# Attention of a vision tower: two images side by side on 128 partitions, queries padded with zeros to 128 weight columns

## The chip, the core and the metric

The kernel runs as one program on one core of a Trainium2 chip. What counts is the device time of one execution, in microseconds (us), as the median of several runs. The engines of the core are called TensorE (PE in the rows, with PEld for its weight loads), VectorE (DVE), ScalarE (ACT), GpSimd (POOL) and SyncE (SP), which here only issues DMAs.

## What is computed

Three stages run one behind the other. A state-space tokenizer turns the input into 64 images of 64 tokens with 512 channels. A class token is put in front of each image (65 tokens), and a layer of attention follows; then comes a mixture-of-experts layer on all 64 x 65 tokens. The change concerns the attention stage and what is handed to it. In the reference that stage is:

```python
h = jnp.concatenate([jnp.broadcast_to(cls_tok, (h.shape[0], 1, h.shape[2])), h], axis=1)
...
def proj(W, bias):
    y = jnp.einsum('bsd,ed->bse', x, W) + bias
    return y.reshape(b, s, H, DK).transpose(0, 2, 1, 3)
Q, K, V = (proj(Wq, bq), proj(Wk, bk), proj(Wv, bv))
scores = jnp.einsum('bhqd,bhkd->bhqk', Q, K) / scale
causal = jnp.triu(jnp.ones((s, s), dtype=bool), k=1)
scores = jnp.where(causal[None, None], -jnp.inf, scores)
attn = jax.nn.softmax(scores, axis=-1)
ctx = jnp.einsum('bhqk,bhkd->bhqd', attn, V)
ctx = ctx.transpose(0, 2, 1, 3).reshape(b, s, d)
out = jnp.einsum('bsd,ed->bse', ctx, Wo) + bo
```

Its input x is the layer norm of h, its result is added to h, and there are 16 heads of 32 channels. The mask is causal, so the class token (position 0) attends to itself alone: its output is the same for all images, and so are its key and its value.

## The kernel before

`attention_phase` works on 16 quads of four images (QB = 4, S = 65, T = 260 token columns). A quad is loaded as [65 tokens, 4 images, 512], normed, and turned (kind `xt`) so that channels lie on the partitions. The projections `q`, `k`, `v` and `wo` are made as hi/lo pairs of fp16: three products each for 4 x 4 blocks of the weight, 48 matmuls with 260 moving columns a kind and quad (L868), the weight block being stationary. Values and outputs come out with channels on the partitions and are turned back to token rows (`vt`, `ot`: L874, L880); the contexts are turned the other way (`ct`, L857).

The inner loop goes over the images b of a quad. For one image TensorE adds the causal mask by an identity matmul (L905, four banks), multiplies the queries with the block-diagonal keys `k_diag`, 4 heads a bank, in fp32 (L908), turns the 16 heads' probabilities one by one (L915), and multiplies each head's probabilities with its values (L926, 16 matmuls with 32 moving columns). One fp32 matmul that isn't a transpose is two records in the trace. Between these steps TensorE's program holds projections and turns of other quads, listed in SLOTS as A0 to B3: v of the next quad with ct of the last beside image 0, wo and vt beside image 1, k and ot beside image 2, q and xt beside image 3.

VectorE takes the maxima and subtracts them (L800, L802), ScalarE takes the exponential (L722), both copy the turned probabilities (L725, L808), and VectorE sums, takes reciprocals and scales the context (L806, L821, L825). GpSimd makes `k_diag` for the next image (L679) and the power -0.5 of the layer norm. Each engine runs its own program in order; semaphores tie them. `run_quads` writes quad 0 and quads 13 to 15 out and runs quads 1 to 12 in a hardware loop of six turns with two quads each.

## Time and profile before

| | us |
|---|---|
| three runs: median (lowest to highest) | 3384.27 (3377.47 to 3388.61) |
| the profiled execution: its time, and its span | 3373.67, 3371.9 |
| TensorE, VectorE, ScalarE, GpSimd busy in the span | 3213.0, 1739.6, 954.0, 198.4 |
| attention stage, first DMA to last store's issue | 426.14 to 1286.44 |

A stretch of 84.3 us is one of the 40 slices of the page. In the rows below, a group line reads: line, engine, operation, output and inputs, shapes, count, then busy us and mean ns of one, then idle time ahead of it and what ended it. A timeline row gives the start and the time from the first start to the last end of the merged instructions. Matmuls overlap in their pipeline, so what one costs in a dense row of them is the distance from start to start, not its own length. The granted clock is 1.00 where TensorE runs at 2.4 GHz throughout, and 0.5 at 1.2 GHz.

### The profile page before, as it was taken

The page shows a single profiled execution, that of the slowest core. Times are in us where ns is not written, and L with a number is a line of the kernel's source. Part 1 is how long each engine was busy: PE and PEld are TensorE (multiplying, and loading weights), DVE is VectorE, ACT ScalarE, POOL GpSimd, SP SyncE. Part 2 cuts the span into 40 slices and gives each one's busy share as a digit, 9 for nine tenths or more (in the row PEclk, how much of TensorE's full clock was granted, in tenths as well). Part 3 has the DMA queues.
Part 4 walks back from the last instruction along what each step waited for, and adds up shares of the span by engine and source line. Part 5 has one row for each costly group of instructions (what it writes and reads, how often), then busy time and mean ns, then how long its engine had stood idle before and what let it go on. Part 6 is the DMA issues. An engine that isn't in the chain of part 4 may idle for free.

```text
span 3371.9 us, 77353 instructions
## 1 busy us (share of the span) xinstructions
PE 3213.0 (95%) x33780; PEld 3060.6 (91%) x33780; DVE 1739.6 (52%) x3381; ACT 954.0 (28%) x1877; POOL 198.4 (6%) x137
## 2 busy tenths in 40 slices
PE   7999879999999987999999999999999999999999
PEld 6999858888888876999999999999999999999999
DVE  5666447666676754544444444444444444444443
ACT  4455313333333323322222222222222222222222
POOL 1100011111111110000000000000000000000000
PEclk9999979999999987999999999999999999999999
DMA  1221011111111112200000000000000000000000
GB/s 52 57 58 45 17 42 39 52 28 51 52 33 46 46 33 89 65 9 17 12 17 17 7 17 12 17 17 12 11 17 12 17 17 7 17 12 17 17 7 11
DMA packets 52026, 94.33 MB, mean 28 GB/s; under 512 B 11724, under 2 KB 20749, under 8 KB 50669
## 3 DMA queue, kind: packets, MB, share of 16 engines
q1 hardware_dynamic: 51693, 89.02, 9.6%
q8 instruction: 315, 5.16, 0.6%
q14 instruction: 18, 0.15, 0.0%
HBM read 63.58 MB, written 25.56 MB: 26 GB/s over the span
## 4 chain that ended last, share of the span: by engine, by line
PE 58%; DVE 1%; issue 1%; ACT 0%; DMA 0%; SPq 0%; POOL 0%; DVEq 0%; POOLq 0%
PE ps_ffn L1379 19%; PE ps_ffn L1381 19%; PE ps_ffn L1380 19%; DVE f_rest_lo L1225 1%; PE ps_ffn L1488 1%; PE ps_ffn L1438 0%; PE ps_ffn L1478 0%; PE ps_ffn L1451 0%; PE ps_ffn L1450 0%; PE ps_ffn L1449 0%; DVE f_y L1312 0%; ACT f_y_hi L1166 0%; DVE f_gate L1305 0%; DMA f_select<-in_select 0%; DVE f_y_lo L1314 0%
## 5 line engine op out<-in xcount | busy, mean ns | idle before, releaser
L1379 PE MATMUL ps_ffn<-f_x_hi,arena 128*128 128x208 f16 x1600 | 407.6, 255 | 35.9 <-issue 35.4
L1381 PE MATMUL ps_ffn<-f_x_hi,arena 128*128 128x208 f16 x1600 | 407.7, 255 | 0.0
L1380 PE MATMUL ps_ffn<-f_x_lo,arena 128*128 128x208 f16 x1600 | 407.6, 255 | 0.0
L1166 ACT ACTIVATE f_y_hi<-f_y 128x416 f16<-128x416 f32 x280 | 154.0, 550 | 669.8 <-DVE f_y L1312 669.8
L1381 PE MATMUL ps_ffn<-f_am_hi,arena 128*128 128x208 f16 x1280 | 323.8, 253 | 3.4 <-issue 3.2
L1379 PE MATMUL ps_ffn<-f_am_hi,arena 128*128 128x208 f16 x1280 | 324.2, 253 | 0.9 <-DVE f_am_lo L1298 0.9
L1380 PE MATMUL ps_ffn<-f_am_lo,arena 128*128 128x208 f16 x1280 | 324.1, 253 | 0.0
L1312 DVE SCALAR_TENSOR_TENSOR f_y<-ps_ffn,f_gate 128x416 f32<-128x416 f32 x280 | 165.5, 591 | 301.3 <-PE ps_ffn L1381 238.7
L1305 DVE TENSOR_TENSOR f_gate<-f_gate,f_weight 128x416 f32<-128x416 f32 x280 | 164.8, 588 | 268.2 <-ACT f_gate L1163 265.0
L1379 PE MATMUL ps_ffn<-f_sum_hi,f_rest_hi 128*128 128x208 f16 x1120 | 283.1, 253 | 0.0
L1381 PE MATMUL ps_ffn<-f_sum_hi,f_rest_lo 128*128 128x208 f16 x1120 | 282.9, 253 | 0.0
L1380 PE MATMUL ps_ffn<-f_sum_lo,f_rest_hi 128*128 128x208 f16 x1120 | 282.8, 253 | 0.0
L1314 DVE TENSOR_TENSOR f_y_lo<-f_y,f_y_hi 128x416 f16<-128x416 f32 x280 | 165.8, 592 | 172.3 <-ACT f_y_hi L1166 172.3
L1379 PE MATMUL ps_ffn<-f_x_hi,f_rest_hi 128*128 128x208 f16 x960 | 242.5, 253 | 1.1 <-ACT f_gate L1163 1.1
L1381 PE MATMUL ps_ffn<-f_x_hi,f_rest_lo 128*128 128x208 f16 x960 | 242.5, 253 | 0.0
L1379 PE MATMUL ps_ffn<-f_am_hi,f_rest_hi 128*128 128x208 f16 x960 | 242.5, 253 | 0.0
L1380 PE MATMUL ps_ffn<-f_x_lo,f_rest_hi 128*128 128x208 f16 x960 | 242.5, 253 | 0.0
L1380 PE MATMUL ps_ffn<-f_am_lo,f_rest_hi 128*128 128x208 f16 x960 | 242.5, 253 | 0.0
L1381 PE MATMUL ps_ffn<-f_am_hi,f_rest_lo 128*128 128x208 f16 x960 | 242.5, 253 | 0.0
L1163 ACT ACTIVATE f_gate<-ps_ffn 128x416 f32<-128x416 f32 x280 | 143.2, 511 | 336.1 <-PE ps_ffn L1381 333.7
L868 PE MATMUL ps_attn<-b_x_hi,attn_hi 128*128 128x260 f16 x768 | 214.5, 279 | 1.1 <-DVE b_x_lo L743 1.1
L868 PE MATMUL ps_attn<-b_x_hi,attn_lo 128*128 128x260 f16 x768 | 213.0, 277 | 0.0
(233 smaller groups left out, 8069.7 us busy)
## 6 DMA issues: line engine op xcount, KB each, us to landing
f_stage<-in_w_ffn SPq DMA_DIRECT2D x20, 448.0 KB, 4.7
b_rows<-tokens SPq DMA_DIRECT2D x16, 520.0 KB
resid<-tokens SPq DMA_DIRECT2D x16, 520.0 KB
mixed<-resid SPq DMA_DIRECT2D x16, 520.0 KB
f_rows<-mixed SPq DMA_DIRECT2D x20, 416.0 KB
f_resid<-mixed SPq DMA_DIRECT2D x20, 416.0 KB
out<-f_resid SPq DMA_DIRECT2D x20, 416.0 KB
b_stage<-in_w_ffn SPq DMA_DIRECT2D x16, 513.0 KB, 3.8
```

What stands on the lines that cost most here:

```text
L868: last = mm(out[:, 0:T], a[:, m, k, j * P:(j + 1) * P], x[:, k], start=k == 0 and i == 0, stop=k == KT - 1 and i == 2)
L1163: cp(gate[:], bank(2 * par), ACT.Silu, scale=W_UNSCALE).then_inc(S["silu"], 1)
L1166: cp(y_hi[:, par, slot], src, ACT.Copy).then_inc(S["yhi"], 1)
L1225: stt(lo, stage[:, c % STAGES, 0:width], W_SCALE, hi, ALU.mult, ALU.subtract).then_inc(S["wlo"], 1)
L1305: tt(gate[:], gate[:], weight[:, slot].unsqueeze(1).broadcast_to([P, 2, T]), ALU.mult).then_inc(S["scaled"], 1)
L1312: stt(dst, bank(2 * par + 1), W_UNSCALE, gate[:], ALU.mult, ALU.mult).then_inc(S["y"], 1)
L1314: tt(y_lo[:, par, slot], dst, y_hi[:, par, slot], ALU.subtract).then_inc(S["ylo"], 1)
L1379: mm(out_ap, hi, x, start=start, stop=False, skip_group_check=skip)
L1380: mm(out_ap, hi, xl, start=False, stop=False, skip_group_check=skip)
L1381: return mm(out_ap, lo, x, start=False, stop=stop, skip_group_check=skip)
L1488: last = nc.tensor.transpose(ps[0:TR, DOWN + u, k * P:(k + 1) * P], o_t[:, k, u * TR:(u + 1) * TR], eye32[:])
```

## The change

Two images now share the partitions: a pair p is 2 x 64 tokens on 128 partitions, without the class token, whose query, key and value are the same for all images and are worked out once ahead of the loop. The 64 images are 32 pairs, two of them a quad (T = 256). The scores of a pair are one tile of 128 queries x 260 keys (4 heads x 65) a bank: the matmul's stationary operand is `q_pad`, 128 columns, of which 64 hold an image's queries and the other 64 zeros, and the two images' products are added up in the same bank. Turning the probabilities takes one 128 x 128 transpose for two heads. The context matmul takes two heads at once against a block-diagonal `v_rows` (128 partitions x 64 columns, zeros off the diagonal), once for each image, which writes to partitions 0 to 63 or 64 to 127. The class key's part of the context is added by VectorE from a product that GpSimd makes. Values and outputs are computed with the tokens as stationary operand and the weight as moving one (512 columns), so that they come out as token rows; the biases of values and outputs are folded into one row that GpSimd adds to the residual. The helpers that planned the slots are gone, and the order is written out.

```diff
+    IMAGES, S, D = mixed.shape
+    KEYS = S - 1
...
+    PAIRS = IMAGES // 2
+    QUADS = PAIRS // 2
+    T = 2 * P
+    SPAN = G * S
+    HP = HEADS // 2
...
+        q_pad = sb("q_pad", [P, 2, KT, 2, T], F32)
...
+        k_diag = sb("k_diag", [P, 2, KT, G, S], F32)
+        v_rows = sb("v_rows", [P, 2, 2, HP, 2 * DK], F32)
...
+        shifted = sb("shifted", [P, KT, G, S], F32)
+        probs = sb("probs", [P, HEADS, KEYS], F32)
...
+        probs_t = sb("probs_t", [P, HP, P], F32)
...
+        SCORES, CTX, TURN, QK, ROWS = 0, 4, 5, 6, 7
...
+                nc.gpsimd.memset(minus_half[:], -0.5)
+                nc.gpsimd.memset(q_pad[:], 0.0)
+                nc.gpsimd.memset(v_rows[:], 0.0).then_inc(s_ones, 1)
...
+                        keys = k_t[:, par, :, at:at + KEYS].unsqueeze(2).broadcast_to([P, KT, G, KEYS])
+                        mine = own_head[:].unsqueeze(1).unsqueeze(3).broadcast_to([P, KT, G, KEYS])
+                        nc.gpsimd.tensor_tensor(k_diag[:, i, :, :, 1:S], keys, mine, ALU.mult).then_inc(s_diag, 1)
...
+                def quad(q, par, prev, nxt, nxt2, nxt3):
...
+                        if r == 0 or nxt:
+                            pool.wait_ge(s_scores, p + 1)
+                            if r:
+                                pool.wait_ge(s_qk, q * 4 + 6)
+                            key_blocks(1 - par if r else par, 1 - r)
+                        pool.wait_ge(s_exp, p + 1)
+                        nc.gpsimd.tensor_tensor(cls_part[:], cls_prob[:].unsqueeze(2).broadcast_to([P, HEADS, DK]),
+                                                v_cls[:], ALU.mult).then_inc(s_part_cls, 1)
+                        pool.wait_ge(s_resid[r], q * 16 + 16)
+                        nc.gpsimd.tensor_tensor(resid[:, r], resid[:, r], out_bias[:], ALU.add).then_inc(s_biased, 1)
+                        if r and nxt3:
+                            root(q + 4)
...
+                        src = src.rearrange("p (b i s) -> p b i s", b=2, i=2)
+                        for i in range(2):
+                            last = cp(q_pad[:, par, j, :, i * 3 * KEYS:i * 3 * KEYS + KEYS], src[:, :, i], ACT.Identity,
+                                      bias=bias[:, 0, j:j + 1], scale=W_UNSCALE)
+                    last.then_inc(s_qk, 1)
...
+                    act.wait_ge(s_vu, p + 1)
+                    for i in range(2):
+                        src = ps[i * KEYS:(i + 1) * KEYS, bank].rearrange("p (c g d) -> p c g d", g=2, d=DK)
+                        for g in range(2):
+                            last = cp(v_rows[g * KEYS:(g + 1) * KEYS, par, i, :, g * DK:(g + 1) * DK], src[:, :, g],
+                                      ACT.Copy, scale=W_UNSCALE)
+                    last.then_inc(s_v, 1)
...
+                        if prev or r:
+                            context_high(p - 1)
+                        act.wait_ge(s_shift, p + 1)
+                        wide = shifted[:].rearrange("p t g k -> p (t g) k")
+                        cp(probs[:], wide[:, :, 1:S], ACT.Exp, scale=DK ** -0.5)
+                        cp(cls_prob[:], wide[:, :, 0], ACT.Exp, scale=DK ** -0.5).then_inc(s_exp, 1)
+                        if nxt:
+                            qk_copy(2 * r, q * 4 + 4 + 2 * r, 1 - par, QK)
+                        act.wait_ge(s_pt, p + 1)
+                        cp(probs_t[:, 0:4], blocks4(SCORES), ACT.Copy).then_inc(s_pt_act, 1)
+                        if r == 0 or nxt:
+                            v_copy(p + 1, 1 - r, ROWS)
+                        if nxt:
+                            qk_copy(2 * r + 1, q * 4 + 5 + 2 * r, 1 - par, QK)
+                        if nxt2:
+                            x_high(p + 5, par, r, ROWS)
+                        if r:
                             act.wait_ge(s_part, q * 16 + 16)
+                            cp(f_hi[:, bass.ds(q * PART, PART)], stage[:], ACT.Copy, scale=W_SCALE).then_inc(s_fhi, 1)
...
+                        tt(shifted[:], scores, top[:].unsqueeze(3).broadcast_to([P, KT, G, S]),
+                           ALU.subtract).then_inc(s_shift, 1)
+                        if prev or r:
+                            context_low(p - 1)
+                        if r == 0 and nxt2:
+                            ln_rows(q + 3)
...
+                        dve.wait_ge(s_ctx, p + 1)
+                        tt(context[:], ps[:, CTX].rearrange("p (h d) -> p h d", d=DK), cls_part[:],
+                           ALU.add).then_inc(s_ctx_sum, 1)
+                        dve.wait_ge(s_ctx_sum, p + 1)
+                        dve.wait_ge(s_recip, p + 1)
+                        tt(context[:], context[:], recip[:].unsqueeze(2).broadcast_to([P, HEADS, DK]),
+                           ALU.mult).then_inc(s_norm, 1)
+                        if prev or r:
+                            add_rows(p - 1, 1 - r)
+                        if nxt2:
+                            x_low(p + 5, par, r, ROWS)
...
+                def row_product(bank, hi, lo, m):
+                    for k in range(KT):
+                        for i, (x, w) in enumerate(((hi, w_hi), (hi, w_lo), (lo, w_hi))):
+                            last = mm(ps[:, bank], x[:, k], w[:, m, k], start=k == 0 and i == 0,
+                                      stop=k == KT - 1 and i == 2)
+                    return last
+                def values(par, half, bank):
+                    at = slice(half * P, half * P + P)
+                    return row_product(bank, x_hi[:, par, :, at], x_lo[:, par, :, at], 2)
...
+                    turn_x(1, 0, ROWS)
+                    turn_x(3, 0, 0)
+                    turn_x(4, 1, 1)
+                    pe.wait_ge(s_xlo, 1)
+                    values(1, 0, 2).then_inc(s_vcls, 1)
...
+                    pe.wait_ge(s_xlo, 3)
+                    for u in range(4):
+                        qk(u, 0, 4 + u)
+                    values(0, 0, 0).then_inc(s_vu, 1)
+                    pe.wait_ge(s_vcls_act, 1)
+                    turn_rows(v_cls[:], 1).then_inc(s_cct, 1)
+                    pe.wait_ge(s_bvlo, 1)
+                    row_product(2, bv_hi, bv_lo, 3).then_inc(s_bo, 1)
+                    pe.wait_ge(s_cclo, 1)
+                    pe.wait_ge(s_kcls_dve, 1)
+                    row_product(3, c_hi, c_lo, 3).then_inc(s_cwo, 1)
...
+                def quad(q, par, prev, nxt, nxt2, nxt3):
+                    for r in range(2):
+                        p = q * 2 + r
+                        if prev or r:
+                            pe.wait_ge(s_pt_act, p)
+                            pe.wait_ge(s_pt_dve, p)
                         for t in range(KT):
+                            mm(ps[:, SCORES + t, 0:SPAN], eye_bf[:], causal[:], start=True, stop=False)
...
+                        pe.wait_ge(s_diag, p * 2 + 2)
                         for t in range(KT):
+                            for i in range(2):
+                                last = mm(ps[:, SCORES + t, 0:SPAN], q_pad[:, par, t, r, i * P:(i + 1) * P],
+                                          k_diag[:, i, t].rearrange("p g k -> p (g k)"), start=False, stop=i == 1)
...
+                        if prev or r:
+                            if prev:
+                                pe.wait_ge(s_added, p - 1)
+                            turn_context(p - 1)
+                        if nxt:
+                            pe.wait_ge(s_qk, q * 4 + 4 + 2 * r)
+                            if r == 0:
+                                pe.wait_ge(s_xlo, p + 5)
+                            qk(2 * r, 1 - par, QK)
+                        if r == 0 or nxt:
+                            if prev or r:
+                                if nxt2 or (nxt and r == 0):
+                                    pe.wait_ge(s_xlo, p + 5)
+                                else:
+                                    pe.wait_ge(s_v, p + 1)
+                            values(1 - par if r else par, 1 - r, ROWS).then_inc(s_vu, 1)
+                        pe.wait_ge(s_exp, p + 1)
+                        for h in range(HP):
+                            last = nc.tensor.transpose(ps[:, SCORES + h // 4, h % 4 * P:h % 4 * P + P],
+                                                       probs[:, 2 * h:2 * h + 2].rearrange("p h k -> p (h k)"), eye32[:])
...
+                        if nxt:
+                            pe.wait_ge(s_qk, q * 4 + 5 + 2 * r)
+                            qk(2 * r + 1, 1 - par, QK)
+                        pe.wait_ge(s_pt_act, p + 1)
+                        pe.wait_ge(s_pt_dve, p + 1)
+                        pe.wait_ge(s_v, p + 1)
+                        for h in range(HP):
+                            for i in range(2):
+                                at = slice(i * KEYS, i * KEYS + KEYS)
+                                last = mm(ps[at, CTX, h * 2 * DK:(h + 1) * 2 * DK], probs_t[:, h, at], v_rows[:, r, i, h],
+                                          start=True, stop=True)
...
+                        if prev or r:
+                            output(p - 1)
+                        if nxt2:
+                            pe.wait_ge(s_v, p + 2)
+                            turn_x(p + 7, r, ROWS)
...
-        causal = sb("causal", [S, KT * S], BF16)
+        causal = sb("causal", [P, SPAN], BF16)
-    mask = np.where(np.arange(65)[None, :] > np.arange(65)[:, None], -1e30, 0.0).astype(ml_dtypes.bfloat16)
+    mask = np.where(np.arange(65)[None, :] > np.arange(1, 65)[:, None], -1e30, 0.0).astype(ml_dtypes.bfloat16)
-        "cls_rows": np.broadcast_to(a["cls_tok"].reshape(1, 512), (64, 512)),
+        "cls_rows": np.broadcast_to(a["cls_tok"].reshape(1, 512), (128, 512)),
-        "eye_bf": np.eye(65).astype(ml_dtypes.bfloat16),
-        "causal": np.tile(mask, (1, 4)),
+        "eye_bf": np.eye(128).astype(ml_dtypes.bfloat16),
+        "causal": np.tile(mask, (2, 4)),
```

How the order moves, on TensorE in the hardware loop: ahead of an image's scores stand, before, the end of a projection, one of the turns, the contexts of the last image and the mask. (Sizes are output partitions x columns; `b_eye` is the identity, `attn_hi` and `attn_lo` the weights.)

```order
L868 MATMUL ps_attn<-b_x_hi,attn_hi 128x260
L868 MATMUL ps_attn<-b_x_lo,attn_hi 128x260
L868 MATMUL ps_attn<-b_x_hi,attn_lo 128x260
L857 MATMUL ps_attn<-b_eye,context 128x65 x4
L926 MATMUL ps_attn<-v_rows,probs_t 65x32 x16
L905 MATMUL ps_attn<-causal,b_eye_bf 65x260 x4
L908 MATMUL ps_attn<-k_diag,q_t 65x260 x4
```

The same place in the changed kernel: the end of a q or k projection, the contexts of a pair, the output projection of the pair before (12 of the 512-wide matmuls in all), one turn of token rows, the mask, the scores, and the turn of the last pair's contexts.

```order
L924 MATMUL ps_attn<-b_x_hi,attn_hi 128x256
L924 MATMUL ps_attn<-b_x_lo,attn_hi 128x256
L924 MATMUL ps_attn<-b_x_hi,attn_lo 128x256
L1033 MATMUL ps_attn<-v_rows,probs_t 64x64 x16
L932 MATMUL ps_attn<-attn_hi,c_hi 128x512
L932 MATMUL ps_attn<-attn_lo,c_hi 128x512
L932 MATMUL ps_attn<-attn_hi,c_lo 128x512
...
L914 MATMUL ps_attn<-b_eye,b_normed 128x128 x4
...
L994 MATMUL ps_attn<-causal,b_eye_bf 128x260 x4
...
L1000 MATMUL ps_attn<-k_diag,q_pad 128x260 x8
...
L943 MATMUL ps_attn<-b_eye,context 128x128 x4
```

What moved: an image's 16 context matmuls with 32 columns became a pair's 16 with 64 columns and 64 output partitions, the 4 score matmuls with 65 output rows became 8 with 128, and the 512-wide products stand where 260-wide ones and a turn stood.

On VectorE, the rows of one image before (image 0 of the loop's first quad; the turned probabilities are copied in between):

```order
L800 TENSOR_REDUCE top<-ps_attn 65x16
L802 TENSOR_TENSOR probs<-ps_attn,top 65x1040
...
L806 TENSOR_REDUCE sums<-probs 65x16
L808 COPY probs_t<-ps_attn 65x520
...
L821 RECIPROCAL recip<-sums 65x16
L825 TENSOR_TENSOR context<-ps_attn,recip 65x512
```

and of one pair now (the first of a quad):

```order
L865 TENSOR_REDUCE top<-ps_attn 128x16
L867 TENSOR_TENSOR shifted<-ps_attn,top 128x1040
L853 TENSOR_TENSOR c_lo<-ps_attn,c_hi 128x512
...
L820 TENSOR_SCALAR b_normed<-b_rows,b_mean,b_rstd 128x512 x2
L874 TENSOR_REDUCE sums<-probs 128x16
L876 COPY probs_t<-ps_attn 128x512
...
L878 TENSOR_TENSOR sums<-sums,cls_prob 128x16
...
L880 RECIPROCAL recip<-sums 128x16
L885 TENSOR_TENSOR context<-ps_attn,cls_part 128x512
L889 TENSOR_TENSOR context<-context,recip 128x512
L858 SCALAR_TENSOR_TENSOR resid<-ps_attn,resid 128x512
```

What moved: the same passes serve two images, the layer norm's rows stand between the maxima and the sums, and the context takes two passes, the first of which adds GpSimd's `cls_part`.

## Rows read from the trace of the kernel before

**Rows 1.** Windows of the attention stage: us; busy time of each engine; granted clock, DMA.

```profile
426.10:463.40 37.30, 23.20 (x192) 19.79 (x192) 15.89 (x42) 8.37 (x20) 4.05 (x4) 0.74 0.29 75
463.40:519.20 55.80, 49.33 (x416) 40.97 (x416) 29.66 (x46) 14.12 (x25) 8.73 (x5) 0.82 0.00 1
519.20:1121.30 602.10, 582.23 (x5956) 503.54 (x5955) 419.68 (x673) 202.87 (x396) 104.79 (x60) 0.97 0.17 44
1121.30:1218.50 97.20, 95.45 (x980) 83.03 (x979) 64.10 (x95) 32.70 (x62) 16.46 (x9) 0.98 0.17 45
1218.50:1286.40 67.90, 52.00 (x403) 43.57 (x401) 30.97 (x42) 14.19 (x25) 5.78 (x3) 0.75 0.07 17
```

**Rows 2.** Timeline of TensorE, two images of the loop: start, us, instruction.

```profile
846.39 0.61 PE L905 MATMUL ps_attn<-causal,b_eye_bf 65*65 65x260 bf16 x4
846.84 1.92 PE L908 MATMUL ps_attn<-k_diag,q_t 128*65 128x260 f32 x8
848.60 0.27 PE L868 MATMUL ps_attn<-b_x_hi,attn_hi 128*128 128x260 f16 x1
...
853.47 1.11 PE L915 MATMUL ps_attn<-b_eye,probs 65*65 65x65 f32 x16
854.42 0.60 PE L880 MATMUL ps_attn<-b_eye,o_t 128*65 128x128 f32 x4
854.86 0.27 PE L868 MATMUL ps_attn<-b_x_hi,attn_hi 128*128 128x260 f16 x1
...
856.62 2.03 PE L926 MATMUL ps_attn<-v_rows,probs_t 65*65 65x32 f32 x32
858.49 0.61 PE L905 MATMUL ps_attn<-causal,b_eye_bf 65*65 65x260 bf16 x4
```

**Rows 3.** Timeline of TensorE around one loop end.

```profile
821.15 1.05 PE L905 MATMUL ps_attn<-causal,b_eye_bf 65*65 65x260 bf16 x4 [3.40 <-issue]
821.99 3.17 PE L908 MATMUL ps_attn<-k_diag,q_t 128*65 128x260 f32 x8
825.00 0.27 PE L868 MATMUL ps_attn<-b_x_hi,attn_hi 128*128 128x260 f16 x1
```

**Rows 4.** Groups by form, 880 to 1080 us: busy, mean ns, idle before.

```profile
L679 POOL TENSOR_TENSOR k_diag<-k_t,own_head 128x1040 f32<-128x1040 f32 x16 | 30.9, 1932 | 132.8 <-PE ps_attn L908 132.8
...
L800 DVE TENSOR_REDUCE top<-ps_attn 65x16 f32<-65x1040 f32 x16 | 19.8, 1237 | 24.3 <-PE ps_attn L908 24.3
L802 DVE TENSOR_TENSOR probs<-ps_attn,top 65x1040 f32<-65x1040 f32 x16 | 19.8, 1237 | 0.6
...
L722 ACT ACTIVATE probs<-probs 65x1040 f32<-65x1040 f32 x16 | 16.9, 1057 | 0.0
...
L825 DVE TENSOR_TENSOR context<-ps_attn,recip 65x512 f32<-65x512 f32 x16 | 11.0, 686 | 0.5
```

**Rows 5.** Timeline of TensorE: other shapes, from the stages before and behind.

```profile
113.02 3.68 PE L437 MATMUL ps_tok<-read_t,wide 128*128 128x64 f32 x32
...
144.62 0.38 PE L410 MATMUL ps_tok<-two_eye,eye 128*128 128x512 f16 x1
144.84 1.95 PE L412 MATMUL ps_tok<-minus_back,inv 128*128 128x128 f32 x16
...
1409.27 0.25 PE L1380 MATMUL ps_ffn<-f_sum_lo,f_rest_hi 128*128 128x208 f16 x1
1409.36 0.25 PE L1381 MATMUL ps_ffn<-f_sum_hi,f_rest_lo 128*128 128x208 f16 x1
1409.54 0.70 PE L1478 MATMUL ps_ffn<-f_route_hi,f_select 32*128 32x208 f16 x6
```

**Rows 6.** Timeline of the stage's start.

```profile
437.64 0.34 SPq L641 DMA_DIRECT2D b_rows<-tokens  x1
...
437.76 1.97 PE L850 MATMUL ps_attn<-b_eye,b_normed 65*128 65x65 f32 x16 [25.31 <-DVE b_normed L784]
...
442.27 2.47 DVE L763 BATCH_NORM_STATS2 b_stats<-b_rows 65x6 f32<-65x512 f32 x4 [1.60 <-DMA b_rows<-tokens]
```

More of the change, by code:

```diff
@@ L929, in _, with turn_x, qk @@
-                run_quads(pe, prologue, quad, lambda: fill(whole(FINISH), 0, True))
+                def turn_x(ready, half, bank):
+                    pe.wait_ge(s_normed, ready)
+                    for k in range(KT):
+                        last = nc.tensor.transpose(ps[:, bank, k * P:k * P + P], normed[:, half, k * P:k * P + P], eye32[:])
+                    last.then_inc(s_xt, 1)
+                def qk(u, par, bank):
+                    m = 1 if u < 2 else 0
+                    for a in range(2):
+                        j = u % 2 * 2 + a
+                        for k in range(KT):
+                            for i, (w, x) in enumerate(((w_hi, x_hi), (w_hi, x_lo), (w_lo, x_hi))):
+                                last = mm(ps[:, bank, a * T:a * T + T], w[:, m, k, j * P:(j + 1) * P], x[:, par, k],
+                                          start=a == 0 and k == 0 and i == 0, stop=a == 1 and k == KT - 1 and i == 2)
+                    last.then_inc(s_qku, 1)
@@ L932, in expert_phase, with epilogue @@
+                def epilogue():
+                    pe.wait_ge(s_added, PAIRS - 1)
+                    turn_context(PAIRS - 1)
+                    output(PAIRS - 1)
+                run_quads(pe, prologue, quad, epilogue)
 def expert_phase(nc, weights, ready_pair, consts, mixed, out):
```

603 lines of the change are left out of this document (275 added, 328 removed).

## The prediction

> **What bounds the stage now.** I read the windows first, since the change touches one of three stages and leaves the others' instructions alone [rows 1]. The five stretches are the stage's start, quad 0, the loop (quads 1 to 12), quads 13 and 14, and quad 15 with the drain; together 860.3 us, a quarter of the span. In the loop TensorE is busy for 582 of 602 us, VectorE for 420, ScalarE for 203 and GpSimd for 105. So TensorE's instruction stream is the bound, and the timeline says what each piece of it costs. I take distances from start to start [rows 2]: mask 0.45 us, an image's scores 1.76 (8 records, 0.22 each), its 16 turned probabilities 0.95 (0.059 each), a turn of four 128-column transposes 0.44 (0.11 each), 12 projection matmuls (1.76 - 0.44) / 12 = 0.11 each, contexts 1.87 (32 records, 0.058 each).
>
> A quad by these prices: 192 projection matmuls 21.3; xt and ct, 32 narrow transposes at 0.059, 1.9; vt and ot, eight turns, 3.5; four times mask, scores, turned probabilities and contexts, 4 x 5.03 = 20.1. The sum is 46.8 us. The loop's 602.1 us less its ends, over 12, is to be compared: at a loop end TensorE stands idle for 3.40 us and then runs at about half speed, mask and scores taking 825.00 - 821.15 = 3.85 us where they take 2.21 [rows 2, 3], so an end costs 3.4 + 1.6 = 5.0 us. There are five between six turns: (602.1 - 25) / 12 = 48.1 us a quad. The prices explain 97%, and 1.3 us a quad is left for small waits.
>
> **What a pair costs on TensorE after the change.** Mask, same columns: 0.45. Scores: 8 matmuls of 260 columns, 16 records at 0.22: 3.52. The padding costs no columns; a pair streams what two images streamed, and a wider stationary operand is hidden as long as its load is shorter than 0.22 us. An fp32 record with 128 weight columns and only 64 moving ones takes at most 3.68 / 32 = 0.115 us, load included [rows 5], so it is hidden. Contexts of the last pair turned: 0.44. Two units of q or k, 48 matmuls of 256 columns, 0.109 each by columns: 5.23. Values, 12 matmuls of 512 columns: such a matmul took 144.84 - 144.62 = 0.22 us [rows 5], so 2.6. Turned probabilities: 8 transposes at 0.11, 0.88. Contexts: 32 records with 64 weight columns and 64 moving ones; nothing of the kind is in the trace. The nearest are 65 weight columns at 0.058 us and 128 weight columns at 0.115, so I take 0.058, 1.87 us, and come back to it. Output: 2.6. One turn of token rows: 0.44. Sum 18.0, a quad 36.1, against 46.8: **10.7 us less a quad**. It comes from the context matmuls (7.5 to 3.7), the turned probabilities (3.8 to 1.8), the turns of v and o that are gone (3.5), the mask (1.8 to 0.9), the 4 class columns (0.5) and the other turns (0.2).
>
> **Whether the other engines keep up.** A pass takes as long on 128 partitions as on 65, since it goes by elements a partition; the prices are in [rows 4]. From the end of a pair's scores: maxima 1.24, subtraction 1.24, exponential 1.06, an allowance of 0.6 for the small exponential of the class column and the signals: 4.1 us until TensorE may turn probabilities. Meanwhile it has the contexts' turn, one q or k unit and the values, 0.44 + 2.6 + 2.6 = 5.6 us. Margin 1.5 us. The copies of the turned probabilities (0.7) and ScalarE's copies lie under the next unit (2.6 us). After the contexts VectorE makes two passes of 0.69 before they can be turned, which stands behind output, turn, mask and scores (7 us). VectorE's list is about 8.2 us a pair, 10.6 with its share of layer norm and weight work; ScalarE's about 7; GpSimd's two key blocks at 1.9, the class product and the bias about 1 each, 5.8. All are far below 18. On SyncE a weight part's load now stands ahead of a store, but both have a quad's time.
>
> **The ends of the stage.** *Start.* Now the class rows are loaded and normed first, and the load of token rows waits until that norm has freed the buffer. A reload took 442.27 - 437.64 = 4.6 us, and from it to normed rows were some 5 us more; the second norm is ready about 9 to 10 us later than the first one was [rows 6]. TensorE's prologue is shorter by a turned set and by vt but has the class keys (48 matmuls bound by weight loads), the class values and two output products: 4 to 6 us more. I add 14 us to the 37.3 of [rows 1]. *Quad 0* takes 55.8 us, 7.7 above a loop quad, at a clock of 0.82. I take 10.7 off for work and 5 for half the excess. *Quads 13 and 14*: 2 x 10.7 = 21. *Quad 15 and drain*, 67.9 us at a clock of 0.75: little is left there to cover the softmax. The warm work falls from 34.5 us (quad 26.4, last context turn, output and output turn 8.1) to 25.2 (pairs 12.4 and 9.8, drain 3.0). Its waits fall from eight to five or so, and half-speed work in proportion, so I take 21 off.
>
> **Sum.** Loop -12 x 10.7 = -128, quads 13 and 14 -21, quad 0 -16, quad 15 and drain -21, start +14: -172 us. Loop ends stay as they are. The profiled execution took 3373.67 us, so it would take 3202; that execution lies 10.6 us under the median shown, by which it would be 3212. I write 3207. A measurement of this kernel tells 0.3%, some 10 us, from no change.
>
> **A rule weighed against the rows.** What is new is that context matmuls write to partitions 0 to 63 and 64 to 127 in turn. In this trace TensorE's one change of the array's shape shows as 1409.54 - 1409.36 = 0.18 us where the same matmul otherwise takes 0.09 [rows 5]: 0.09 us for going from 128 rows to 32. The sum holds nothing for it. The Trainium skill, TensorEngine Tiling (Array Packing), Key Properties, says that changing the tiling mode, and not merely the tile, drains TensorE. By that rule a pair pays twice, into the contexts and out of them, 0.2 us, 6 us in all; the trace agrees that a change of mode costs something, and shows nothing of a change of tile. The same title says there that different tiles load weights and multiply in parallel, by which the contexts could be cheaper than my price; that is a rival below.
>
> **Rivals.**
> *B, the two halves overlap.* If the load for one half of the columns runs beside the product of the other, a pair's contexts take half, 0.94 us less, 32 x 0.94 = 30 us: 3177. For it speaks that the two tiles are independent; against it that in [rows 2] 0.058 a record may be the price of issuing it. The rule of the last paragraph's end is this rival.
> *C, every change of half costs.* With the 0.09 us of [rows 5] at each of 16 matmuls, 1.45 us a pair, 46 us: 3253. For it speaks that row; against it that there the number of rows changed and here only the place.
> *D, the change makes the kernel slower.* Were every context record to wait until the one before had left the array, at its own length in a dense row (2.03 - 31 x 0.058 = 0.23 us), a pair would pay 32 x 0.17 = 5.5 us more, 176 us, and the gain would be just gone. The mechanism decides from 172 / 1024 = 0.17 us a record; with the half clock that such thin stretches can bring (as in [rows 3]) it would be 0.4 us a record, 350 us more, 3557. No row shows fp32 matmuls so spread out while nothing holds them back.
> *E, the softmax chain outgrows its cover.* The margin of 1.5 us goes if ScalarE or VectorE is late by more, for instance since the chain starts behind copies of the last pair. Each us a pair beyond it is 32 us: 3239 for one. Before, the chain was covered with less slack and the loop still ran at 97% busy.
>
> **Chances and range.** A, the sum as it stands (3190 to 3225): 0.62. B 0.10. C 0.17. E 0.07. D 0.04. The range holds A, B, C and part of E: 3172 to 3262; A's own is 3190 to 3225. Slower by over 0.3% only in D, and within 0.3% in a part of it too small to give more than 0.01; faster 0.95.
>
> **What would show it.** Right: a loop quad near 37.5 us, context records near 0.058 us apart, scores 3.5 us a pair, the maxima's wait for scores as VectorE's largest, no wait of TensorE for the exponential in the loop, first mask of the stage about 51 us after its first DMA. Wrong: gaps between the halves' matmuls (C, D), TensorE waiting for ScalarE's exponential or copies (E), a clock below 0.9 in the loop.

## The result, and the profile after

The changed kernel takes 3099.04 us (median of 4 runs, 3093.34 to 3101.81); the kernel before took 3381.76 in the runs beside it. The ratio is 0.916, 95% interval 0.9138 to 0.9182: 283 us less. 3207 was forecast, 3172 to 3262: the direction held, the size was forecast too small, and the time lies below the range.

The profiled execution takes 3101.81 us, its span 3100.0; the page says

```profile
span 3100.0 us, 70268 instructions
...
PE 2980.1 (96%) x30416; PEld 2799.8 (90%) x30416; DVE 1534.1 (49%) x3047; ACT 898.8 (29%) x1849; POOL 270.8 (9%) x206
```

The windows of the attention stage answer to [rows 1]: start, quad 0, the loop, quads 13 and 14, quad 15 with the drain (columns as there).

```profile
428.80:472.30 43.50, 27.47 (x216) 19.21 (x217) 16.03 (x45) 10.17 (x24) 11.50 (x10) 0.78 0.27 86
472.30:503.90 31.60, 31.58 (x264) 24.68 (x265) 19.95 (x39) 11.27 (x28) 13.76 (x10) 1.00 0.08 26
503.90:919.30 415.40, 415.40 (x3363) 316.13 (x3362) 261.36 (x409) 160.91 (x372) 154.40 (x108) 1.00 0.21 61
919.30:987.60 68.30, 68.30 (x554) 51.73 (x552) 36.77 (x47) 27.16 (x62) 24.27 (x16) 1.00 0.18 47
...
987.60:1027.90 40.30, 30.16 (x181) 18.62 (x179) 19.83 (x25) 7.68 (x14) 8.34 (x6) 0.83 0.18 46
```

In the loop TensorE is busy for the whole 415.40 us at a granted clock of 1.00: nothing but its own instruction stream binds there. A pair's mask stands every 17.31 us, a quad is 34.6 us where the forecast had 48.1 - 10.7 = 37.4.

The stretches, against the rows of before and the forecast:

| stretch | before | after | change | forecast |
|---|---|---|---|---|
| start | 37.3 | 43.5 | +6.2 | +14 |
| quad 0 | 55.8 | 31.6 | -24.2 | -16 |
| loop, 12 quads | 602.1 | 415.4 | -186.7 | -128 |
| quads 13, 14 | 97.2 | 68.3 | -28.9 | -21 |
| quad 15, drain | 67.9 | 40.3 | -27.6 | -21 |
| sum | 860.3 | 599.1 | -261.2 | -172 |

The two profiled spans are 271.9 us apart. Of the 10.7 us that the table leaves, 10.2 are in the expert stage, whose instructions the change leaves alone; it is taken up last.

The timeline of TensorE over one pair of the loop answers to [rows 2].

```profile
551.53 0.27 PE L924 MATMUL ps_attn<-b_x_hi,attn_lo 128*128 128x256 f16 x1
551.74 1.15 PE L1033 MATMUL ps_attn<-v_rows,probs_t 128*64 128x64 f32 x32
552.82 0.39 PE L932 MATMUL ps_attn<-attn_hi,c_hi 128*128 128x512 f16 x1
...
555.42 0.60 PE L914 MATMUL ps_attn<-b_eye,b_normed 128*128 128x128 f32 x4
555.86 0.61 PE L994 MATMUL ps_attn<-causal,b_eye_bf 128*128 128x260 bf16 x4
556.30 3.67 PE L1000 MATMUL ps_attn<-k_diag,q_pad 128*128 128x260 f32 x16
559.81 0.60 PE L943 MATMUL ps_attn<-b_eye,context 128*128 128x128 f32 x4
560.25 0.27 PE L924 MATMUL ps_attn<-b_x_hi,attn_hi 128*128 128x256 f16 x1
...
565.46 1.04 PE L1021 MATMUL ps_attn<-b_eye,probs 128*128 128x128 f32 x8
```

From start to start, scores take 559.81 - 556.30 = 3.51 us (forecast 3.52), mask, turn of contexts and turn of token rows 0.44 each, output 555.42 - 552.82 = 2.60. Contexts take 552.82 - 551.74 = 1.08 where 1.87 was forecast.

The loop's ends are gone. In before TensorE's waits (us in all, times, longest) in the loop's window were

```profile
PE ps_attn L905 <- issue: 17.1, 5, 3.5
PE ps_attn L850 <- DVE b_x_lo L743: 2.8, 12, 0.2
```

and of the DMA queues (packets, MB, share) q8, which brings instructions, had moved there

```profile
q8 instruction: 58, 0.95, 0.7%
```

58 packets, though a loop repeats the same code. The loop of after shows four, and no wait of TensorE at all:

```profile
q8 instruction: 4, 0.07, 0.1%
```

### The profile page after: what moved, and what is told of

Its sections match the earlier page's. It is cut to its first block, busy times and chain, and to the rows that moved or that the text cites. A ratio compares the mean times of both kernels' runs of the same rounds, so it can differ in the third digit from the quotient of the medians.

```text
span 3100.0 us, 70268 instructions
## 1 busy us (share of the span) xinstructions
PE 2980.1 (96%) x30416; PEld 2799.8 (90%) x30416; DVE 1534.1 (49%) x3047; ACT 898.8 (29%) x1849; POOL 270.8 (9%) x206
## 3 DMA queue, kind: packets, MB, share of 16 engines
q1 hardware_dynamic: 53377, 89.74, 10.2%
## 4 chain that ended last, share of the span: by engine, by line
PE 63%; DVE 1%; issue 1%; ACT 0%; DMA 0%; SPq 0%; POOL 0%; DVEq 0%; POOLq 0%
PE ps_ffn L1497 20%; PE ps_ffn L1498 20%; PE ps_ffn L1499 20%; DVE f_rest_lo L1343 1%; PE ps_ffn L1606 1%; PE ps_ffn L1556 0%; PE ps_ffn L1596 0%; PE ps_ffn L1568 0%; PE ps_ffn L1569 0%; PE ps_ffn L1567 0%; DVE f_y L1430 0%; ACT f_y_hi L1284 0%; DVE f_gate L1423 0%; DVE f_y_lo L1432 0%; DMA f_select<-in_select 0%
## 5 line engine op out<-in xcount | busy, mean ns | idle before, releaser
L1497 PEld LDWEIGHTS ps_ffn<-f_x_hi,arena 128*128 128x128 f16 x1600 | 157.6, 98 | 40.0 <-issue 39.0
L1498 PE MATMUL ps_ffn<-f_y_lo,arena 128*128 128x208 f16 x640 | 161.7, 253 | 0.0
```

The source lines that it names most:

```text
L1497: mm(out_ap, hi, x, start=start, stop=False, skip_group_check=skip)
L1498: mm(out_ap, hi, xl, start=False, stop=False, skip_group_check=skip)
```

## Experiments

All times are medians, beside runs of the kernel before of 3378.6 to 3382.2 us. "After" is 3099.04.

### Four quads in a turn

```diff
-            with eng.Fori(0, (QUADS - 4) // 2) as i:
-                quad(i * 2 + 1, 1, True, True, True, True)
-                quad(i * 2 + 2, 0, True, True, True, True)
+            with eng.Fori(0, (QUADS - 4) // 4) as i:
+                for j in range(4):
+                    quad(i * 4 + (j + 1), (j + 1) % 2, True, True, True, True)
```

> The changed kernel with its hardware loop of six turns of two quads written as three turns of four quads: same instructions, a loop body twice as long (some 2,240 TensorE records of matmul and weight load, where the kernel before has 2,000 and the changed one 1,120). Theory F (a loop's instructions are fetched again each turn unless the body is short enough to be held; the refetch behind the branch is what stalled the kernel before): instruction packets reappear in the loop, and its two loop ends show an idle TensorE of about 3.4 us without a releaser and half speed behind it, so 8 to 12 us slower. Theory G (loop ends vanished because long 512-wide matmuls stand ahead of the branch and cover it): no stall, no difference within 3 us.

3112.73 us, ratio 0.9201 (0.9186 to 0.9217). TensorE's waits in its loop (510 to 920 us), and the instruction queue there:

```profile
PE ps_attn L994 <- issue: 1.6, 2, 0.9
```

```profile
q8 instruction: 31, 0.51, 0.5%
```

The fetches are back, and so is an idle time at each of the two turns' ends, though of 0.8 us and not of 3.4. So the stall belongs to the length of a turn's body. TensorE's matmuls in one turn are 3363 / 6 = 560 in after (held), 5956 / 6 = 993 in before and twice 560, some 1120, here (fetched anew each turn). Quad 15 begins 1.9 us later, which the drain takes back; the 10.8 us by which the profiled span is longer are in the expert stage (last section).

### Contexts at the end of a pair

```diff
-                        for h in range(HP):
-                            for i in range(2):
-                                at = slice(i * KEYS, i * KEYS + KEYS)
-                                last = mm(ps[at, CTX, h * 2 * DK:(h + 1) * 2 * DK], probs_t[:, h, at], v_rows[:, r, i, h],
-                                          start=True, stop=True)
-                        last.then_inc(s_ctx, 1)
                         if prev or r:
                             output(p - 1)
                         if nxt2:
                             pe.wait_ge(s_v, p + 2)
                             turn_x(p + 7, r, ROWS)
+                        for h in range(HP):
+                            for i in range(2):
+                                at = slice(i * KEYS, i * KEYS + KEYS)
+                                last = mm(ps[at, CTX, h * 2 * DK:(h + 1) * 2 * DK], probs_t[:, h, at], v_rows[:, r, i, h],
+                                          start=True, stop=True)
+                        last.then_inc(s_ctx, 1)
```

> The changed kernel with a pair's 32 short context records moved behind the output projection and the turn, so that they stand last ahead of the loop's branch. Theory G (cover) wants loop ends of 3 us or more at the five turns, 15 to 30 us slower. Theory F (body held) wants no stall at the loop ends. Either way VectorE's context passes and the low half of x come about 3 us later in the pair; by the trace of the changed kernel they have 4 us of room, so no change or at most 1 us a pair (32 us) if the room is less, and that as a wait in each pair, not at loop ends.

3104.45 us, 0.9177 (0.9162 to 0.9192). No wait at a loop end and a period of 17.31 us throughout: with two quads a turn, what stands ahead of the jump makes no difference, so it is not the long matmuls there that removed the stalls.

### Both at once

The two edits above together.

> The kernel after with four quads in a turn of the loop (3112.7) and, in it, the contexts at the end of every pair (as in the version that measured 3104.5 with two quads a turn). In the four-quad version a loop end showed an idle 0.85 to 1.05 us of TensorE behind 3 us of long matmuls, in before 3.40 us behind context matmuls of 0.058 us each. If the price of a loop end is a fetch of fixed length that runs while TensorE works off what has already been issued to it, then short instructions ahead of the jump cover less of it: here about 1 us of contexts stands there in place of about 3 us of output and turn, so each of the two loop ends shows 2 to 3.5 us idle. If what stands ahead of the jump does not matter: 0.85 to 1.05 us again. In the time this is 2 to 5 us beside 3113, hardly to be told; the rows of the loop ends decide.

3120.14 us, 0.9224 (0.9208 to 0.9239). The waits in its loop, and the timeline behind one end of a turn:

```profile
PE ps_attn L994 <- issue: 6.2, 2, 3.2
```

```profile
645.84 0.60 PE L994 MATMUL ps_attn<-causal,b_eye_bf 128*128 128x260 bf16 x4 [2.99 <-issue]
646.28 5.36 PE L1000 MATMUL ps_attn<-k_diag,q_pad 128*128 128x260 f32 x16
651.48 0.60 PE L943 MATMUL ps_attn<-b_eye,context 128*128 128x128 f32 x4
```

The idle time is 3.1 us an end, near the 3.4 of before [rows 3]. Beside the four-quad version this shows that what stands ahead of the jump sets its size: behind about 3 us of long matmuls 0.8 us of it is left, behind 1 us of short ones 3.1. The masks on either side of this end are 20.37 us apart and the next two 18.98, instead of 17.31, so the end costs 4.7 us: 3.1 idle, and 1.6 of slower work behind it. The scores take 651.48 - 646.28 = 5.20 us there instead of 3.51, at a granted clock of 0.59 in the 4.2 us from the first mask on; in the four-quad version the clock stayed at 1.00 behind its 0.7 us of idle time at 642.6. Two ends at some 4.8 us instead of 1.0 are the 7 us by which this version is slower than the four-quad one, where 2 to 5 were expected.

### The kernel before, its loop written out

```diff
-            with eng.Fori(0, (QUADS - 4) // 2) as i:
+            for i in range((QUADS - 4) // 2):
```

> The kernel before, with the turns of its loop of quads written out one after another for every engine; nothing else differs. Theory F (the loop ends of before are the price of jumping back in a loop whose body is too large to be kept, so that its instructions are fetched anew): the idle 3.4 us at a turn's end and the slow stretch behind it go, five ends of 5.0 to 6.2 us, 25 to 31 us less than before: 3351 to 3357, and the first turned probabilities of the stage follow each other in even quads. Rival G (the ends are a wait of the schedule, such as SyncE's or a copy's, that comes round every second quad): they stay, 3382 within 10. Rival: straight instructions must be fetched all the same, so the idle time is spread over the quads and the sum stays, 3375 to 3382.

3340.80 us, 0.9888 (0.9859 to 0.9918), 38 us less than before. The window of the same 12 quads, beside 602.10 in [rows 1], and TensorE's waits in it:

```profile
527.00:1098.20 571.20, 568.42 (x5955) 496.82 (x5953) 419.16 (x673) 202.93 (x396) 104.79 (x60) 1.00 0.17 46
```

```profile
PE ps_attn L850 <- DVE b_x_lo L743: 2.8, 12, 0.2
```

The five ends cost 602.1 - 571.2 = 30.9 us, 6.2 each, and nothing takes their place: straight code is fetched too (47 packets in this window), but ahead of its use. A quad of before is 571.2 / 12 = 47.6 us. By the profiled spans the whole difference is 31.6 us: besides the ends the expert stage is 9.9 us shorter, and quad 0 6.9 longer at a clock of 0.73 (0.82 before); which of the two comes again in other executions is open, and the medians differ by 38.

### The halves one after the other

```diff
-                        for h in range(HP):
-                            for i in range(2):
+                        for i in range(2):
+                            for h in range(HP):
                                 at = slice(i * KEYS, i * KEYS + KEYS)
```

> The changed kernel with the context matmuls of image 0 (output partitions 0 to 63) for all eight head pairs first, then those of image 1 (64 to 127), instead of in turn. Theory B (the weight load for one half of the columns runs beside the product of the other half): without the alternation the records go back to 0.058 us each, contexts cost 1.87 us a pair instead of 0.90, +0.97 x 32 = 31 us. Rival (a 64-column load is simply cheaper, or matmuls of this size are issued at 0.028 us anyway): no difference within 3 us.

3127.38 us, 0.9244 (0.9228 to 0.9261): 28 us more. The same 32 records; only their order is changed:

```profile
574.92 1.90 PE L1033 MATMUL ps_attn<-v_rows,probs_t 128*64 128x64 f32 x32
576.75 0.39 PE L932 MATMUL ps_attn<-attn_hi,c_hi 128*128 128x512 f16 x1
```

Contexts take 1.83 us instead of 1.08, and a pair 18.05 instead of 17.31. Matmuls that write to the two halves of the columns in turn overlap; those that follow each other in one half don't, and cost the 0.058 us each of [rows 2]. 32 pairs x 0.74 = 24 of the 28 us.

### Queries without their zeros

```diff
-        q_pad = sb("q_pad", [P, 2, KT, 2, T], F32)
+        q_t = sb("q_t", [P, 2, KT, T], F32)
...
-                                last = mm(ps[:, SCORES + t, 0:SPAN], q_pad[:, par, t, r, i * P:(i + 1) * P],
-                                          k_diag[:, i, t].rearrange("p g k -> p (g k)"), start=False, stop=i == 1)
+                                at = r * P + i * KEYS
+                                last = mm(ps[i * KEYS:(i + 1) * KEYS, SCORES + t, 0:SPAN], q_t[:, par, t, at:at + KEYS],
+                                          k_diag[:, i, t].rearrange("p g k -> p (g k)"), start=False, stop=True)
```

> The changed kernel without the padding: the score matmuls take an image's 64 queries as 64 weight columns and write partitions 0 to 63 or 64 to 127 in turn; ScalarE copies queries as it copies keys, and the memset of the padded tile is gone. Theory B, carried over: the two halves stream at the same time, 16 records of 0.22 us take half, 1.76 us less a pair, 56 us faster; the softmax chain loses nothing of its cover, as it starts behind the scores. Rival P (with 260 moving columns the moving operand's stream is what limits, and it isn't shared): scores stay at 3.5 us, within 5 us of the changed kernel, or up to 0.1 us a pair slower for the change of tiling.

3053.01 us, 0.9032 (0.9019 to 0.9046), and 3055.91, 0.9042 (0.9029 to 0.9055), when it was run again:

> The unpadded version once more, unchanged, beside the one above on the same chip, since the difference of 6 us to be told is 0.2%: 3053 within 5.

ScalarE now copies the queries as it copies the keys, and the padded tile need not be cleared. 46 us less than after, where 56 were expected. Its timeline:

```profile
562.87 0.61 PE L988 MATMUL ps_attn<-causal,b_eye_bf 128*128 128x260 bf16 x4
563.41 1.97 PE L995 MATMUL ps_attn<-k_diag,q_t 128*64 128x260 f32 x16
565.31 0.66 PE L937 MATMUL ps_attn<-b_eye,context 128*128 128x128 f32 x4
```

The scores' 16 records take 1.90 us instead of 3.51: two of 0.22 run side by side. The first stands 0.54 behind the mask, where full width has 0.44, so going into the halves costs 0.10. A pair takes 15.85 us, 1.46 less, and not the 1.76 of the expectation: 1.61 less in the scores, and some 0.15 more for going in and out. The padding is what forgoes this.

### A longer softmax chain

```diff
+                        for i in range(1):
+                            nc.vector.tensor_reduce(spare[:, r, i], scores, AX.X, ALU.max)
                         nc.vector.tensor_reduce(top[:], scores, AX.X, ALU.max).then_inc(s_top, 1)
```

> The kernel after, with the maxima of every pair computed twice on VectorE (one more pass of 1.24 us over the scores, into a tile that nobody reads, ahead of the pass that counts), so the softmax chain is 1.24 us longer in each of 32 pairs. In the trace of after the exponentials are ready about 1.8 us before TensorE comes to turn them (563.7 against 565.5). If TensorE's own instruction stream alone binds the loop: pair period 17.31 as it was, 0 to 4 us more in all, from quad 15, where the chain is open: 3099 to 3104. If the chain binds (rival E of the prediction, or a loop bound by a ring through VectorE): 32 x 1.24 = 40 us more, 3139.

3104.55 us, 0.9187 (0.9161 to 0.9213), pair period 17.31, no wait in the loop; of the 5.5 us more, 3.9 stand in quad 15, whose two masks are 17.45 us apart instead of 13.54. With `range(3)`:

> The kernel after, with three more such passes, 3.72 us more in each pair's softmax chain, 1.9 us past the margin of 1.8. Expected if the margin is what it seems: pair period 17.31 + 1.9 = 19.2 in the loop, and TensorE waits for the exponentials; 30 x 1.9 + 2 x 3.7 = 64 us more, 3163. If VectorE has so much room that the schedule absorbs it: 3099 within 10. If the chain already binds: 32 x 3.72 = 119 more, 3218.

3168.31 us, 0.9375 (0.9348 to 0.9401), pair period 19.20, 1.89 more. TensorE's waits from 510 to 900 us:

```profile
PE ps_attn L1024 <- ACT cls_prob L776: 32.3, 20, 1.6
```

The chain has 1.8 us of slack a pair: one more pass of 1.24 disappears in it, of three the part beyond it comes out (3.72 - 1.8 = 1.9). The forecast's margin of 1.5 was about right, and rival E was not there.

### One stretch of halves

Of the version without zeros: contexts at the end of a pair, and the mask in halves.

```diff
                         for t in range(KT):
-                            mm(ps[:, SCORES + t, 0:SPAN], eye_bf[:], causal[:], start=True, stop=False)
+                            for i in range(2):
+                                at = slice(i * KEYS, i * KEYS + KEYS)
+                                mm(ps[at, SCORES + t, 0:SPAN], eye_bf[:, at], causal[:], start=True, stop=False)
```

> The version with 64-column query weights that measured 3053.0, and in it the contexts moved to the end of a pair and the mask too written by halves of 64 columns, so that contexts, mask and scores of the next pair are one stretch in which TensorE works on 64-column halves. If entering and leaving such a stretch costs (about 0.09 us in and 0.05 to 0.09 out, as the rows of after and of that version show), a pair saves one entry and one exit, and by the same rows a second pair of them at the mask (a full-width piece between two stretches): 15.85 less 0.15 to 0.35, 5 to 11 us less in all, 3042 to 3048. If mask matmuls of 64 columns do not overlap (bf16 at 260 columns, twice as many): 0.45 more a pair, 3060 to 3067. If the ends of stretches cost nothing: 3053 within 5.

3068.79 us, 0.9085 (0.9059 to 0.9111): 16 us more, where 5 to 11 less were expected. The periods alternate, 15.66 and 16.79 us. The waits, and VectorE's timeline behind the contexts of every second pair:

```profile
PE ps_attn L1018 <- ACT cls_prob L769: 10.3, 13, 0.9
```

```profile
568.26 2.69 DVE L891 SCALAR_TENSOR_TENSOR arena<-b_stage,arena 128x1026 f32 x1
570.88 1.23 DVE L859 TENSOR_REDUCE top<-ps_attn 128x16 f32<-128x1040 f32 x1
```

The contexts moved next to the following scores, but the weights' pass of 2.69 us that VectorE runs behind them did not move: it now stood ahead of the maxima, and the slack was gone. So it was put ahead of the contexts' passes, and ScalarE's pass over the same weights (1.06 us) ahead of its copies:

```diff
+                        if r:
+                            dve.wait_ge(s_fhi, q + 1)
+                            stt(f_lo[:, bass.ds(q * PART, PART)], stage[:], W_SCALE, f_hi[:, bass.ds(q * PART, PART)],
+                                ALU.mult, ALU.subtract).then_inc(s_flo, 1)
                         dve.wait_ge(s_part_cls, p + 1)
                         dve.wait_ge(s_ctx, p + 1)
```

> The one-stretch version (3068.8), with the feed-forward weights' passes (ScalarE 1.06 us, VectorE 2.69 us in every second pair) moved from behind the contexts to in front of them, where VectorE stands idle for 3.65 us. In the one-stretch version these 2.69 us stood ahead of the maxima of the next pair, and TensorE waited 0.86 us for the exponentials in every second pair, whose period was 16.79 us against 15.66. If that pass was the cause of the miss: all pairs at 15.66, no wait of TensorE for exponentials, 14 x 1.1 = 16 us less than 3068.8, so 3053 less 32 x 0.19 = 6, 3047. If something else held every second pair back: still 16.79, 3065 to 3069. If a stretch's ends cost nothing and 15.66 came from elsewhere: 3053, as the unpadded version run beside it.

3051.31 us, 0.9029 (0.9015 to 0.9043). No wait of TensorE for the exponential is left, and the periods are 15.66 and 15.77: the weights' passes were the cause, and by the rows above VectorE's, which stood ahead of the maxima. Against the version without zeros beside it (3055.91) this is 4.6 us, 0.15%; the two intervals overlap, and only the rows (15.72 against 15.85 a pair, 4 us in all) say that it is real. The expectation had 0.19 us a pair and 3047; the one long stretch saves 0.13. It is the fastest version here, 48 us below after.

## Why the prediction was off

By the profiled executions 271.9 us fell instead of 172, 99.9 more. Of these 58.7 are in the loop, 30.5 at the two ends of the stage and 10.2 in the expert stage. Two steps of the working account for 49 us of the loop's miss: the price of the contexts, and the loop ends that were kept.

**"Contexts: 32 records at 0.058 us, 1.87 us" was mis-sized.** The records of the two halves overlap, and they take 1.08 us with the cost of going in and out. This is rival B (0.10), almost at its price: 0.79 us a pair by the rows, 0.74 by the period of the grouped version, where 0.94 was reckoned. By the period that is 18 us on the loop's 24 pairs and 24 on all 32. The doubt held against it, that 0.058 may be the price of issuing a record, is answered by the grouped order: it is the price of two records in the same half.

By the Trainium skill, TensorEngine Tiling (Array Packing), Key Properties, different tiles load weights and multiply in parallel: the trace agrees (1.08 against 1.83 us). It also says that a change of mode drains the engine, and of a change of tile alone it asks nothing. The trace agrees: the first context record stands 551.74 - 551.53 = 0.21 us behind the last projection matmul, where those are 0.11 apart, and the entry into the scores' halves costs 0.10 us, while rival C's 0.09 us at each of 16 matmuls is not there.

**"Loop ends stay as they are" was wrong.** The ends were 30.9 us of the loop of before, shown by writing it out; I had priced them at 25 and kept them. They are a property of the body's length: a turn with 993 or some 1120 of TensorE's matmuls is fetched anew, one with 560 is not, and the change shortened the turn from the one to the other. [Rows 3] showed `<-issue` and nothing that was waited for, and I took that for fixed; the instruction queue's 58 packets in the window of the loop were there to be read. The price was low because [rows 3] is the mildest of the five ends. Here it is beside another one (columns as in [rows 1]):

```profile
821.00:826.00 5.00, 4.85 (x21) 3.26 (x22) 0.80 (x1) 0.00 (x0) 0.75 (x1) 0.66 0.52 113
921.00:931.00 10.00, 9.37 (x56) 6.75 (x56) 2.90 (x3) 2.21 (x5) 1.92 (x1) 0.70 0.27 76
```

By these clocks TensorE ran at half speed for 3.4 us behind the first and for 6 us behind the second, and the other three are like the second. By the distances of the masks the end of [rows 3] cost 5.2 us, the other four 6.0 to 6.7.

The Trainium skill, Runtime: NRT & Kernel Launch, Instruction fetch mechanics, states that a taken branch whose target is no longer held forces a fetch before execution can go on. The trace agrees, with 3.1 to 3.4 us idle where nothing covers it.

**Small waits.** 1.3 us a quad were carried over. 0.5 of them were the ends' underpriced part ((30.9 - 25) / 12); the other 0.8 is the excess of the written-out quad (47.6) over its price (46.8), of which 2.8 / 12 = 0.2 are the waits for `b_x_lo` and the rest is open. It is not in the quad of after, whose price with contexts at 1.08 is 36.1 - 2 x 0.79 = 34.5 and whose time is 34.6. Together with the two steps above the loop closes: 128 + 30.9 + 18 + 0.8 x 12 = 187, measured 186.7.

**What held.** Scores 3.52 (3.51), mask, turns and projections, so that the grouped version's period, 18.05 us, is the 18.0 of the forecast; a pass on 128 partitions as long as on 65; no wait for the exponential, and the margin under it. "The padding costs no columns" held too, but against before only: it costs 1.46 us a pair against leaving it out. The half clock in rival D's price leaned on [rows 3], where TensorE had stood idle for 3.40 us; that thin stretches bring it no run here shows.

**The ends of the stage.** Quad 0 gained 24.2 us, not 16. I compared it with a full loop quad and so saw an excess of only 7.7 us, of which I took off 5. But quad 0 of before has no output, no contexts' turn and no turn of outputs: 48 projection matmuls, 16 narrow transposes and four turns of outputs, 5.3 + 0.9 + 1.8 = 8.0 us by the prices. Its work was 46.8 - 8.0 = 38.8 us and its excess 17. In after quad 0 lacks only pair 0's contexts' turn and output, 3.0 us, which leaves 34.6 - 3.0 = 31.6, and 31.6 was measured. So the work fell by 7.2 and not by 10.7, and the whole excess went. Before, it was 6.4 us of waits,

```profile
PE ps_attn L915 <- ACT probs L722: 5.4, 3, 2.4
PE ps_attn L874 <- DVE v_rows L745: 0.8, 1, 0.8
PE ps_attn L850 <- DVE b_x_lo L743: 0.2, 1, 0.2
```

and, by the clock of 0.82, some 20 us at half speed, which cost an estimated 10. After, there is no wait and the clock is 1.00; no experiment isolates why. Quads 13 and 14 gained 28.9: 2 x 13 as in the loop, and most of the rest is before's wait of 1.5 us and its clock of 0.98. Quad 15 and the drain gained 27.6. TensorE's idle time there fell from 15.9 to 10.1 us and the work by 9.3 + 1.6 = 10.9 us, 9.3 as forecast and 1.6 for the cheaper contexts of two pairs. By the clocks of 0.75 and 0.83 the time at half speed fell from 34 to 14 us, worth an estimated 10, where I had let it fall in proportion to the waits. TensorE's waits from quad 13 to the end of the drain, all in quad 15 and behind it, are

```profile
PE ps_attn L1021 <- ACT cls_prob L775: 4.2, 2, 3.4
PE ps_attn L1033 <- ACT probs_t L779: 1.7, 2, 0.8
PE ps_attn L932 <- DVE c_lo L853: 1.5, 1, 1.5
PE ps_attn L943 <- DVE resid L858: 0.9, 1, 0.9
```

Six waits, 8.3 us in all, near the "five or so" of the forecast. The start grew by 6.2 and not 14:

```profile
436.79 1.08 PE L914 MATMUL ps_attn<-b_eye,b_normed 128*128 128x128 f32 x4 [21.62 <-DVE b_normed L820]
444.27 1.97 PE L914 MATMUL ps_attn<-b_eye,b_normed 128*128 128x128 f32 x8 [6.39 <-DVE b_normed L820]
...
449.59 0.17 PE L956 MATMUL ps_attn<-b_x_hi,attn_hi 128*128 128x1 f16 x1
...
450.80 0.27 PE L924 MATMUL ps_attn<-b_x_hi,attn_hi 128*128 128x256 f16 x1
```

The second norm came 7.5 us behind the first (9 to 10 forecast), and the 48 class-key matmuls took 450.80 - 449.59 = 1.2 us where "4 to 6 us more" had counted them as bound by weight loads: with one moving column a record costs 0.025 us.

## What to carry to other kernels

Where matmuls fill 64 of the 128 columns, let successive ones alternate between the halves: the same 32 records took 1.08 us in turn and 1.83 in groups, and zeros that widen such an operand to full width forgo it. When a loop's end shows idle time put down to issue and the instruction queue is busy inside the loop, suspect that the body is too long to be held, as here with 993 matmuls a turn and not with 560; shorten the turn, write it out, or put long instructions ahead of the jump. Look at all the ends, not at one. And when a consumer is moved next to the producer of the next round, move what the other engines run behind it too.

## What was not expected of the hardware

The expert stage, the same instructions in every version, is not equally long. The last windows of the profiled executions of before and after:

```profile
1301.00:3371.90 2070.90, 2022.24 (x22640) 2005.30 (x22640) 935.93 (x2051) 489.73 (x963) 31.29 (x39) 0.99 0.06 18
```

```profile
1039.30:3100.00 2060.70, 2015.79 (x22640) 2002.08 (x22640) 936.61 (x2051) 489.61 (x963) 31.15 (x39) 1.00 0.06 18
```

It takes 2071 us in before (2070.9) and in both four-quad versions (2071.6 and 2071.0), the three whose attention loop is fetched anew, and 2060 to 2064 in the ten others. So 10 of the 272 us between the profiled spans are not in the attention stage, and the four-quad versions are some 10 us slower for it. TensorE's idle time put down to issue in this stage, before and after:

```profile
PE ps_ffn L1379 <- issue: 35.4, 17, 2.8
PE ps_ffn L1381 <- issue: 3.2, 9, 0.6
```

```profile
PE ps_ffn L1497 <- issue: 35.0, 17, 2.5
```

This stage is a hardware loop too, and in every version each of its 17 turn ends shows about 2 us of such idle time, 35 us in all. That is twice the 17.1 us idle at the five ends that the change removed, and the change leaves it untouched; no version here writes this loop out. The three slow ones show seven to nine further idle times of 0.2 to 0.6 us, about 3 us behind an end, and a clock at half for 3.4 us behind four of the ends, where the others have one or two such stretches. In before that is 3.6 us more idle time and 6.4 us more busy time (2022.24 against 2015.79, at a clock of 0.99 against 1.00), which is the 10 us. The instruction packets of the stage are as many in the one as in the other (213 and 214). The three profiles agree with each other and differ from all ten others, so it is hardly chance; how a loop of an earlier stage could bring it about was not tried and stays open.

That a record with one moving column takes 0.025 us, and that context records of two halves average 1.08 / 32 = 0.034 us with entry and exit, is the other surprise: every record of [rows 2] took at least 0.058.
